# Attention and mixture of experts on one core: low part of a unit and shift of a later one change places on VectorE

## The chip, the cores and the metric

The kernel runs on one core of one Trainium2 chip. The metric is device time in microseconds (us). The engines are TensorE (PE in the profile; its weight loads PEld), VectorE (DVE), ScalarE (ACT), GpSimd (POOL) and SyncE (SP), each with its own queue of instructions.

## What is computed

The input is one sequence of 4096 tokens of 256 features, float32. A transformer block before normalisation runs over it: causal attention with one head, and a mixture of 8 experts of which each token takes the best 2.

```
x = x + attn(layernorm(x))          # Q, K, V = x Wq^T, x Wk^T, x Wv^T
                                    # softmax(causal(Q K^T / 16)) V Wo^T
x = x + moe(layernorm(x))           # per token: top 2 of softmax(x Wg), weights made to sum to 1
                                    # expert e: relu(x W1[e] + b1[e]) W2[e] + b2[e]
```

## The kernel before

Every float32 product is made of three TensorE products: a number is split into a high part, which ScalarE rounds, and a low part, the remainder, which VectorE makes as original minus high part. high·high, high·low and low·high are summed.

Attention goes by pairs of token tiles, 256 queries at a time. A block b (0 to 15) is one such pair of queries, and a unit (b,i), i from 0 to b, is the block against one pair of key tiles; unit (b,0) is the diagonal one, where the causal mask is added, and is 384 columns wide instead of 512. There are 136 units. The code runs over steps s. Step s makes the scores of unit s on TensorE (`scores`); the products of probabilities and values (`weigh_values`) come later, since the maximum of the whole block has to be known first:

```
LEAD, SUB_AHEAD, EXP_AHEAD, LOW_AHEAD = 5, 3, 2, 1
steps.append(max(last(b) + LEAD, steps[-1] + 1 if steps else 0))   # PV_STEP, the product step of unit u
def unit_ahead(s, ahead):
    return PV_AT.get(s + ahead)
```

`last(b)` is the step of the block's last scores. The products of block b so begin at step last(b) + 5, and one step without a product stands between the products of two blocks. A unit passes through the engines like this:

1. ScalarE copies the scores out of PSUM into a slot of `ring` (`save_scores`, L691).
2. VectorE takes a running maximum over the units of the block (`running_max`, L888). At the block's last unit it is folded into `block_max` (L896), TensorE transposes that (`transpose_max`, L488), VectorE reduces it (`max_of_queries`, L900), TensorE spreads it (`spread_max`, L494), and ScalarE copies it to `max_all` (`save_max`, L697).
3. Three steps before the unit's product, VectorE subtracts `max_all` in place (`shift`, L914; for the diagonal unit L909 and L910). Only the first unit of a block has to wait for `max_all`.
4. Two steps before, ScalarE takes the exponential (`exps`, L701), which waits for the shift.
5. One step before, ScalarE rounds it to `p_hi` (`p_high`, L707), which waits for the exponential and for the product two units earlier, whose buffer it takes, and VectorE makes `ring_lo` (`p_low`, one of the uses of L844), which waits for `p_hi`.
6. TensorE waits for `p_low` and runs the products L512, L514 and L516.

Each engine runs its queue in the order of the code. On VectorE one step is, in order: `attention_out` of a block whose products have ended (L923 to L946: division by the sum, residual, statistics), the low parts of values, queries and x (L844), `choose` and `slots` for the routing of a finished block (L956 to L983), `max_of_queries`, the two calls that the change touches, `running_max`, statistics of later x, and near the end of attention the low parts of W1. On ScalarE one step is: the high parts of values, queries and x, `save_max`, `p_high`, `save_scores`, `exps`, normalisation of finished rows (L714) and of later x (L669), and the high part of W1 (L728). GpSimd computes the scale factors of the normalisations and the ranks of the routing, and scatters finished rows to their expert's list in DRAM (L1268). SyncE loads and stores; its wait for the shift of the last unit (`sp.wait_ge(shifted, NU)`, L372), ahead of the load of b1, stands in its queue behind the store of the last block's `x1`.

After the attention the rows are read back by expert, and two products per tile of rows follow.

Of the kernel before, what the change touches and what calls it, by code (L numbers as in the profile page):

```python
# [35 lines left out]
LEAD, SUB_AHEAD, EXP_AHEAD, LOW_AHEAD = 5, 3, 2, 1  # L36
# [10 lines left out]
def last(b):  # L47
    return first(b) + b
# [44 lines left out]
def moe_block(nc, x, wq, wk, wv, wo, wg, w1, b1, w2, b2, out):  # L93
# [4 lines left out]
    with es:  # L98
# [165 lines left out]
        def at_step(steps, s):  # L264
            return [n for n, at_s in enumerate(steps) if at_s == s]

        def unit_ahead(s, ahead):
            return PV_AT.get(s + ahead)
# [12 lines left out]
        def width(u):  # L281
            return 3 * P if UNITS[u][1] == 0 else 4 * P

        def slot(u):
            return ring[:, SLOT[u], 0:width(u)]
# [31 lines left out]
        def to3(ap, n):  # L317
            return ap.rearrange("p (c n) -> p c n", n=n)
# [521 lines left out]
        def _(dve):  # L840
            V = nc.vector

            def low(dst, src, high):
                return V.tensor_tensor(dst, src, high.bitcast(F32), ALU.subtract)  # L844
# [13 lines left out]
            def xt_low(p, src):  # L858
                dve.wait_ge(xt_hi_done, p + 1)
                low(xt_lo[:, :, toks(p)], to3(src, 2 * P), xt_hi[:, :, toks(p)]).then_inc(xt_done, 1)  # L860

            def v_low(p):
                dve.wait_ge(v_hi_done, p + 1)
                low(v_lo[:, 2 * p:2 * p + 2], ps_v[:, :, 0:VL], v_hi[:, 2 * p:2 * p + 2, 0:VL]).then_inc(v_done, 1)

            def q_low(p):
                dve.wait_ge(q_hi_done, p + 1)
                low(q_lo[:, p % 2], to3(ps_x, 2 * P), q_hi[:, p % 2]).then_inc(q_done, 1)
# [29 lines left out]
            def max_of_queries(b):  # L898
                dve.wait_ge(max_t_ps, b + 1)
                V.tensor_reduce(q_max[:], to3(ps_m[:, 0:2 * P], P), AX.X, ALU.max).then_inc(q_max_done, 1)  # L900

            def shift(u):
                b, i = UNITS[u]
                if i == 0:
                    dve.wait_ge(max_all_done, b + 1)
                    dve.wait_ge(block_max_done, b + 1)
                    apart(dve)
                    m = max_all[:]
                    V.tensor_tensor(slot(u)[:, 0:2 * P], slot(u)[:, 0:2 * P], m, ALU.subtract)  # L909
                    ins = V.tensor_tensor(slot(u)[:, 2 * P:3 * P], slot(u)[:, 2 * P:3 * P], m[:, P:2 * P],  # L910
                                          ALU.subtract)
                else:
                    m = max_all[:, None, :].to_broadcast([P, 2, 2 * P])
                    ins = V.tensor_tensor(to3(slot(u), 2 * P), to3(slot(u), 2 * P), m, ALU.subtract)  # L914
                ins.then_inc(shifted, 1)

            def p_low(u):
                dve.wait_ge(p_hi_done, u + 1)
                low(ring_lo[:, SLOT[u], 0:width(u)], slot(u), p_hi[:, u % 2, 0:width(u)]).then_inc(p_done, 1)

            def attention_out(b):
                dve.wait_ge(pv_done, last(b) + 1)
                V.reciprocal(inv_sum[:], ps_o[:, :, VL:VL + 1]).then_inc(inv_done, 1)  # L923
                dve.wait_ge(inv_done, b + 1)
                dve.wait_ge(res_loaded, 16 * (b + 1))
                if b > 0:
                    dve.wait_ge(x1_stored, 16 * b)
                    dve.wait_ge(x2_ready, 2 * b)
                apart(dve)
                for k in range(2):  # L930
                    V.scalar_tensor_tensor(x1[:, k], ps_o[:, k, 0:D], inv_sum[:, k], x_res[:, k], ALU.mult, ALU.add  # L931
                                           ).then_inc(x1_done, 1)

                for k in range(2):
                    ins = V.scalar_tensor_tensor(logit[:, k], ps_o[:, k, D:VL], inv_sum[:, k], x_logit[:, 2 * b + k],
                                                 ALU.mult, ALU.add)
                ins.then_inc(logit_ready, 1)
                for k in range(2):
                    dve.wait_ge(x1_done, 2 * b + k + 1)
                    V.bn_stats(stat2[:, k], x1[:, k]).then_inc(x1_stats1, 1)  # L940
                dve.wait_ge(x1_stats1, 2 * b + 2)
                if b > 0:
                    dve.wait_ge(x1_scaled, b)
                apart(dve)
                for k in range(2):
                    ins = V.bn_aggr(mv2[:, k], stat2[:, k])  # L946
                ins.then_inc(x1_stats, 1)

            def choose(b):
                dve.wait_ge(logit_ready, b + 1)  # L950
                if b > 0:
                    dve.wait_ge(hot_ready, b)
                    dve.wait_ge(row_ready, b)
                apart(dve)
                for k in range(2):
                    ins = V.max(top[:, k], logit[:, k])  # L956
                ins.then_inc(top_chain, 1)
                dve.wait_ge(top_chain, 3 * b + 1)
                apart(dve)
                for k in range(2):  # L960
                    ins = V.max_index(top_i[:, k], top[:, k], logit[:, k])
                ins.then_inc(top_chain, 1)
                V.tensor_tensor(top_gap[:], top[:, :, 1], top[:, :, 0], ALU.subtract).then_inc(gap_ready, 1)
                dve.wait_ge(top_chain, 3 * b + 2)
                apart(dve)
                V.tensor_copy(top_f[:], top_i[:, :, 0:2]).then_inc(top_chain, 1)
                dve.wait_ge(top_chain, 3 * b + 3)
                apart(dve)
                V.tensor_tensor(hot[:], iota_e[:, None, None, :].to_broadcast([P, 2, 2, E]),
                                top_f[:, :, :, None].to_broadcast([P, 2, 2, E]), ALU.is_equal).then_inc(top_ready, 1)  # L970

            def slots(b):
                dve.wait_ge(rank_ps, b + 1)
                dve.wait_ge(ex_ready, b + 1)
                if b > 0:
                    dve.wait_ge(row_ready, b)
                apart(dve)
                V.tensor_tensor(junk[:], ps_rank.rearrange("p (k e) -> p k e", e=E)[:, :, None, :].to_broadcast([P, 2, 2, E]),
                                hot[:], ALU.mult).then_inc(slot_chain, 1)
                V.tensor_scalar(den[:, 0], ex[:], 1.0, None, ALU.add).then_inc(slot_chain, 1)  # L980
                dve.wait_ge(slot_chain, 2 * b + 2)
                V.tensor_reduce(slot_f[:], junk[:], AX.X, ALU.add)
                V.reciprocal(den[:, 1], den[:, 0]).then_inc(slots_ready, 1)  # L983
# [5 lines left out]
            def w2_low(i):  # L989
                e = W2_ORDER[i]  # L990
                dve.wait_ge(w2_hi_done, i + 1)
                low(w2_lo[:, e, 0:HC * D], w2_lo[:, e, 0:HC * D].bitcast(F32), w2_hi[:, e, 0:HC * D]).then_inc(w2_done, 1)
# [24 lines left out]
            for s in range(END):  # L1017
                for b in at_step(OUT_STEP, s):
                    attention_out(b)
                for p in at_step(V_STEP, s):  # L1020
                    v_low(p)
                for p in at_step(Q_STEP, s):
                    q_low(p)
                for p in at_step(T_STEP, s):
                    xt_low(p, ps_x)
                for b in at_step(L_STEP, s):
                    choose(b)
                    if b == NP2 - 1:
                        w2_low(0)
                for b in at_step(R_STEP, s):  # L1030
                    slots(b)
                for b in range(NP2):
                    if s == last(b) + 1:
                        max_of_queries(b)
                u = unit_ahead(s, SUB_AHEAD)
                if u is not None:
                    shift(u)
                u = unit_ahead(s, LOW_AHEAD)
                if u is not None:
                    p_low(u)  # L1040
                if s < NU:
                    running_max(s)
                for p in at_step(T_STEP, s):
                    if p + 2 < NP2:
                        x_statistics(p + 2)
                for e in at_step(W1_STEP, s - W1_WAIT):
                    w1_low(e)
# [275 lines left out]
```

## Time and profile before

| | |
|---|---|
| median of 3 runs | 809.68 us (808.25 to 811.67) |
| profiled execution | 813.24 us, of which the profile's span is 811.5 us |
| TensorE busy | 735.4 us, 91% of the span |
| VectorE busy | 566.3 us, 70% |
| ScalarE busy | 416.5 us, 51% |
| GpSimd busy | 300.5 us, 37% |
| attention | to about 525 us of the span, the experts after it |

A row of a timeline gives the start in us from the span's start, the duration in us, the engine, the line of the kernel, what is written from what, and in square brackets the idle time of the engine before it with what ended that. A row of the waits says which engine at which line waited for which, with total, number and longest. Instructions of one engine overlap a little, so one can start just before the end of the one ahead of it.

### The profile page before, as it was taken

The numbers are of one execution on the slowest core, as the hardware profiler recorded it, in microseconds if no ns is written. First come the engines' busy times: TensorE is split into PE (matmuls) and PEld (weight loads), VectorE is DVE, ScalarE is ACT, GpSimd is POOL, SyncE is SP. The second block draws the span as 40 slices with busy tenths as digits, with TensorE's granted clock in tenths as the row PEclk, the third lists the DMA queues.
The fourth block names the chain that finished last, engine by engine and source line by source line (L and its number), as shares of the span: only waits on it lengthen the run. The fifth ranks groups of instructions, "written<-read, shape, count | busy, mean of one in ns | idle before, by whom it ended". The sixth has DMA issues, their size and how long they took to land.

```text
span 811.5 us, 18238 instructions
## 1 busy us (share of the span) xinstructions
PE 735.4 (91%) x5523; PEld 698.1 (86%) x5524; DVE 566.3 (70%) x1403; ACT 416.5 (51%) x837; POOL 300.5 (37%) x446
## 2 busy tenths in 40 slices
PE   6888898998999999999999997808999999999995
PEld 5888898998999999999999996707988998899994
DVE  3687777876768686767676888657666666666663
ACT  3656556664556575656565775632343434433342
POOL 6125564343235050414050503131444444444444
PEclk9999999998999999999999998958999999999998
DMA  6001221111111010000010431672444444444443
GB/s 214 34 28 53 66 80 63 37 60 40 40 40 41 15 53 27 28 27 27 18 38 1 157 105 56 204 262 47 80 79 72 74 75 78 77 70 75 77 74 40
DMA packets 46113, 55.43 MB, mean 68 GB/s; under 512 B 4832, under 2 KB 41440, under 8 KB 45792
## 3 DMA queue, kind: packets, MB, share of 16 engines
q1 hardware_dynamic: 31088, 34.63, 14.2%
q0 software_dynamic: 13568, 18.90, 12.9%
q10 hardware_dynamic: 1392, 1.07, 0.4%
q8 instruction: 36, 0.59, 0.3%
q14 instruction: 29, 0.24, 0.1%
HBM read 30.43 MB, written 24.15 MB: 67 GB/s over the span
## 4 chain that ended last, share of the span: by engine, by line
PE 76%; DVE 11%; issue 3%; ACT 3%; DMA 2%; POOL 2%; ACTq 1%; DVEq 0%; POOLq 0%; SPq 0%
PE ps L424 46%; PE ps L512 8%; PE ps L516 7%; PE ps L514 7%; PE ps L626 4%; PE ps L602 2%; DVE ring_lo L844 2%; DVE x L931 2%; DVE stat L940 1%; DVE pair_max L888 1%; DMA w_lo<-in_L_ffn_W 1%; POOL xg_rows L1268 1%; DVE ring L914 1%; DMA wg_sb<-in_L_ffn_Wg 1%; DVE w_lo L844 1%
## 5 line engine op out<-in xcount | busy, mean ns | idle before, releaser
L512 PE MATMUL ps<-v_hi,p_hi 128*128 128x266 f32 x528 | 159.3, 302 | 19.2 <-DVE ring_lo L844 18.7
L1292 POOL DMA_INDIRECT out<-y_sb,xf x71 | 110.5, 1557 | 157.0 <-ACT y_sb L815 124.4
L424 PE MATMUL ps<-q_hi,xt_hi 128*128 128x256 f32 (+1 forms) x544 | 155.0, 285 | 0.1
L424 PE MATMUL ps<-q_lo,xt_hi 128*128 128x256 f32 (+1 forms) x544 | 153.6, 282 | 0.0
L424 PE MATMUL ps<-q_hi,xt_lo 128*128 128x256 f32 (+1 forms) x544 | 153.4, 282 | 0.0
L516 PE MATMUL ps<-v_hi,ring_lo 128*128 128x266 f32 x528 | 152.8, 289 | 0.0
L514 PE MATMUL ps<-v_lo,p_hi 128*128 128x264 f32 x528 | 152.4, 289 | 0.0
L512 PEld LDWEIGHTS ps<-v_hi,p_hi 128*128 128x128 f32 x528 | 101.5, 192 | 24.8 <-issue 17.8
L691 ACT COPY ring<-ps 128x512 f32<-128x512 f32 (+1 forms) x136 | 77.9, 573 | 68.5 <-PE ps L424 68.5
L424 PEld LDWEIGHTS ps<-q_hi,xt_hi 128*128 128x128 f32 x544 | 103.8, 191 | 0.3 <-ACT ring L691 0.3
L424 PEld LDWEIGHTS ps<-q_lo,xt_hi 128*128 128x128 f32 x544 | 103.9, 191 | 0.0
L424 PEld LDWEIGHTS ps<-q_hi,xt_lo 128*128 128x128 f32 x544 | 103.8, 191 | 0.0
L844 DVE TENSOR_TENSOR ring_lo<-ring,p_hi 128x512 fp32r<-128x512 f32 (+1 forms) x136 | 91.2, 670 | 17.9 <-ACT p_hi L707 17.9
L514 PEld LDWEIGHTS ps<-v_lo,p_hi 128*128 128x128 f32 x528 | 102.7, 195 | 0.0
L516 PEld LDWEIGHTS ps<-v_hi,ring_lo 128*128 128x128 f32 x528 | 101.9, 193 | 0.0
L707 ACT CAST p_hi<-ring 128x512 fp32r<-128x512 f32 (+1 forms) x136 | 82.6, 607 | 29.5 <-PE ps L516 28.7
L806 ACT ACTIVATE ht_hi<-ps 128x512 fp32r<-128x512 f32 x71 | 42.4, 598 | 106.0 <-PE ps L626 106.0
L888 DVE TENSOR_TENSOR pair_max<-ring,pair_max 128x512 f32<-128x512 f32 x105 | 72.5, 690 | 29.5 <-ACT ring L691 29.1
L1228 POOL TENSOR_SCALAR x_var<-mv 128x2 f32<-128x2 f32 x16 | 6.6, 413 | 220.0 <-DVE mv L946 219.9
L701 ACT ACTIVATE ring<-ring 128x512 f32<-128x512 f32 (+1 forms) x136 | 84.5, 621 | 3.0 <-DVE ring L914 2.8
L424 PE MATMUL ps<-w_hi,ht_hi 128*128 x284 | 85.6, 301 | 0.1
L1268 POOL DMA_INDIRECT xg_rows<-rows,slot_i x64 | 72.6, 1135 | 27.4 <-issue 14.0
(187 smaller groups left out, 1687.6 us busy)
## 6 DMA issues: line engine op xcount, KB each, us to landing
xf<-xg_rows SPq DMA_DIRECT2D x71, 130.0 KB, 2.3
w_lo<-in_L_ffn_W SPq DMA_DIRECT2D x16, 512.0 KB, 3.8
x_res<-in_L_attn_in_features SPq DMA_DIRECT2D x16, 256.0 KB, 2.9
out<-x SPq DMA_DIRECT2D x16, 256.0 KB, 2.2
ring<-in_L_attn_in_features SPq DMA_DIRECT2D x8, 256.0 KB, 2.8
b_sb<-in_L_ffn_b SPq DMA_DIRECT2D x1, 2048.0 KB, 7.2
x_early<-in_L_attn_in_features SPq DMA_DIRECT2D x6, 256.0 KB, 6.6
out<-y_sb,xf POOLq DMA_INDIRECT x71, 3.8
```

The source lines that it names most:

```text
L424: ins = nc.tensor.matmul(dst, a, b, start=start and k == 0, stop=stop and k == n - 1, skip_group_check=not check)
L512: nc.tensor.matmul(ps_o[:, j], hi, v_hi[:, kt], start=i == 0 and n == 0, stop=False, skip_group_check=True)
L514: nc.tensor.matmul(ps_o[:, j, 0:VL], hi, v_lo[:, kt], start=False, stop=False, skip_group_check=True)
L516: ins = nc.tensor.matmul(ps_o[:, j], lo, v_hi[:, kt], start=False, stop=end, skip_group_check=True)
L691: copy(slot(u), ps_s[:, u % 2, 0:width(u)]).then_inc(scores_saved, 1)
L701: nc.scalar.activation(slot(u), slot(u), ACT.Exp, scale=SCALE).then_inc(exp_done, 1)
L707: copy(p_hi[:, u % 2, 0:width(u)], slot(u)).then_inc(p_hi_done, 1)
L806: nc.scalar.activation(ht_hi[:, u % 2].rearrange("p c n -> p (c n)"), ps[:, 4 + u % 2, :], ACT.Relu).then_inc(ht_hi_done, 1)
L844: return V.tensor_tensor(dst, src, high.bitcast(F32), ALU.subtract)
L888: ins = V.tensor_tensor(pair_max[:], to3(slot(u), 2 * P), so_far, ALU.max)
L1268: G.indirect_dma_start(out=xg, out_offset=bass.IndirectOffsetOnAxis(ap=slot_i[:, j, c:c + 1].bitcast(U32), axis=0), in_=rows[:, j, :], in_ ...
L1292: G.indirect_dma_start(out=out, out_offset=bass.IndirectOffsetOnAxis(ap=xf[:, u, C_TOK:C_TOK + 1].bitcast(U32), axis=0), in_=y_sb[:, u], i ...
```

## The change

In VectorE's loop over the steps the two calls change places: first the low part of the unit whose product comes in the next step, then the shift of the unit whose product comes three steps on. Waits, operands and buffers of both are as before, and so is everything else in the loop and on the other engines.

```diff
                 for b in range(NP2):
                     if s == last(b) + 1:
                         max_of_queries(b)
+                u = unit_ahead(s, LOW_AHEAD)
+                if u is not None:
+                    p_low(u)
                 u = unit_ahead(s, SUB_AHEAD)
                 if u is not None:
                     shift(u)
-                u = unit_ahead(s, LOW_AHEAD)
-                if u is not None:
-                    p_low(u)
                 if s < NU:
                     running_max(s)
```

## Rows read from the trace of the kernel before

**Rows 1.** the page, part 1: busy us, share and instructions of each engine
```profile
PE 735.4 (91%) x5523; PEld 698.1 (86%) x5524; DVE 566.3 (70%) x1403; ACT 416.5 (51%) x837; POOL 300.5 (37%) x446
```

**Rows 2.** waits: engine, line, releaser, us in total, times, longest us
```profile
PE ps L512 <- DVE ring_lo L844: 18.7, 20, 4.0
DVE ring_lo L844 <- ACT p_hi L707: 17.9, 42, 4.4
```

**Rows 3.** timeline, start of block 11's products: start us, us, engine, line, instruction, idle before
```profile
319.93 0.51 ACT L707 CAST p_hi<-ring 128x384 fp32r<-128x384 f32 x1
...
322.74 0.66 DVE L914 TENSOR_TENSOR ring<-ring,max_all 128x512 f32<-128x512 f32 x1
323.32 0.55 DVE L844 TENSOR_TENSOR ring_lo<-ring,p_hi 128x384 fp32r<-128x384 f32 x1
...
324.01 0.36 PE L512 MATMUL ps<-v_hi,p_hi 128*128 128x266 f32 x1 [0.85 <-DVE ring_lo L844]
```

**Rows 4.** timeline of TensorE: first product of unit (10,0)
```profile
286.41 0.36 PE L512 MATMUL ps<-v_hi,p_hi 128*128 128x266 f32 x1 [0.42 <-DVE ring_lo L844]
```

**Rows 5.** timeline of VectorE: a running maximum of the long stretch
```profile
336.76 0.69 DVE L888 TENSOR_TENSOR pair_max<-ring,pair_max 128x512 f32<-128x512 f32 x1 [0.65 <-ACT ring L691]
```

**Rows 6.** timeline, ScalarE and VectorE: steps with a new max_all, blocks 0 and 2
```profile
46.55 0.52 ACT L707 CAST p_hi<-ring 128x384 fp32r<-128x384 f32 x1
46.79 0.43 DVE L909 TENSOR_TENSOR ring<-ring,max_all 128x256 f32<-128x256 f32 x1 [0.85 <-ACT max_all L697]
...
76.14 0.62 ACT L707 CAST p_hi<-ring 128x512 fp32r<-128x512 f32 x1
76.37 0.42 DVE L909 TENSOR_TENSOR ring<-ring,max_all 128x256 f32<-128x256 f32 x1 [0.85 <-ACT max_all L697]
```

**Rows 7.** chain that ended last, 78 to 80 us: start us, us, what
```profile
78.84 0.47 POOL rows L1252
```

**Rows 8.** timeline of VectorE: running maximum after block 6's new max_all
```profile
174.70 0.69 DVE L888 TENSOR_TENSOR pair_max<-ring,pair_max 128x512 f32<-128x512 f32 x1 [0.61 <-ACT ring L691]
```

**Rows 9.** timeline of TensorE: transposes of the block maximum at 88 us
```profile
88.33 0.44 PE L488 MATMUL ps<-ident,block_max 128*128 128x128 f32 x2 [1.06 <-DVE block_max L896]
```

**Rows 10.** timeline of ScalarE: the normalisation at 121 us
```profile
121.65 0.60 ACT L669 ACTIVATE ring<-ring,x_bias,x_rstd 128x256 f32<-128x256 f32 x1 [2.90 <-POOL x_bias L1205]
```

**Rows 11.** timeline of VectorE and TensorE, 184 to 200 us
```profile
184.97 0.69 DVE L844 TENSOR_TENSOR xt_lo<-ps,xt_hi 128x512 fp32r<-128x512 f32 x1 [0.45 <-ACT xt_hi L675]
...
197.44 0.69 DVE L844 TENSOR_TENSOR ring_lo<-ring,p_hi 128x512 fp32r<-128x512 f32 x1 [4.39 <-ACT p_hi L707]
...
199.32 0.69 PE L488 MATMUL ps<-ident,block_max 128*128 128x128 f32 x2 [3.28 <-DVE block_max L896]
```

**Rows 12.** timeline of VectorE and TensorE: unit (8,3)
```profile
224.50 0.69 DVE L844 TENSOR_TENSOR ring_lo<-ring,p_hi 128x512 fp32r<-128x512 f32 x1 [0.84 <-ACT p_hi L707]
225.45 0.29 PE L512 MATMUL ps<-v_hi,p_hi 128*128 128x266 f32 x1
```

**Rows 13.** timeline of ScalarE and VectorE at the start of block 15's products
```profile
487.55 0.62 ACT L707 CAST p_hi<-ring 128x512 fp32r<-128x512 f32 x1
487.78 0.42 DVE L909 TENSOR_TENSOR ring<-ring,max_all 128x256 f32<-128x256 f32 x1
...
488.44 0.52 ACT L701 ACTIVATE ring<-ring 128x384 f32<-128x384 f32 x1 [0.27 <-DVE ring L910]
...
489.94 1.22 DVE L844 TENSOR_TENSOR w_lo<-w_lo,w_hi 128x1024 fp32r<-128x1024 f32 x1 [0.32 <-ACT w_hi L728]
```

**Rows 14.** timeline of VectorE and ScalarE among the last 13 units
```profile
507.42 0.69 DVE L844 TENSOR_TENSOR ring_lo<-ring,p_hi 128x512 fp32r<-128x512 f32 x1 [0.40 <-ACT p_hi L707]
...
508.83 0.63 ACT L701 ACTIVATE ring<-ring 128x512 f32<-128x512 f32 x1
```

**Rows 15.** stretches: from:to us, busy (instructions) per engine, granted clock, DMA
```profile
199.30:206.00 6.70, 6.68 (x33) 6.68 (x34) 1.91 (x5) 1.26 (x3) 0.00 (x0) 0.54 0.01 2
206.00:212.00 6.00, 6.00 (x52) 6.00 (x51) 4.12 (x9) 2.90 (x6) 0.00 (x0) 1.00 0.00 1
```

## The prediction

> **What bounds the kernel now.** I read the busy shares first: TensorE is busy 91% of the span, VectorE 70% [rows 1]. Time can therefore only come from what TensorE waits for, so the table of waits came next: at the head of a unit's value products (L512) it waits 20 times for `ring_lo`, the tile that `p_low` writes, 18.7 us in all [rows 2]. Then I went through the timeline of all engines, unit by unit, and asked of each of these stalls what stands ahead of `p_low` on VectorE. The same table shows the other side: 42 times `p_low` itself waits for ScalarE's `p_hi` [rows 2], and there the shift, which now runs ahead of that wait, will come to stand behind it. All times below are shifts against the profiled execution, 813.24 us with a span of 811.5; it lies 3.56 us above the median of the runs shown, 809.68, to which the sum is carried over at the end.
>
> **The change part by part.** Nothing is added or removed. Per step two VectorE instructions swap places, `p_low` of the next unit and `shift` of the unit three product steps on. No DMA and no other queue is touched.
>
> *The gain.* When a block of queries ends, VectorE runs `attention_out`, then the shift, then `p_low` of the next block's first unit (b,0). In block 11 `p_hi` was there at 320.44 (319.93 and 0.51 long), the shift started at 322.74, `p_low` only at 323.32, and TensorE stood 0.85 us [rows 3]. With `p_low` at 322.74 TensorE starts 322.74 − 323.32 = −0.58 us. What is ahead on VectorE hangs on TensorE's last product of the old block, so this repeats per block: units (4,0), (6,0), (7,0), (9,0) and (11,0) to (14,0), eight stalls of 0.85 or 0.86, each long enough for the whole 0.58; (3,0) and (5,0) stand longer. At (10,0) and (8,0) the stall is 0.42 [rows 4]; I take 0.5 there, between 0.42 and 0.58. The unit after it, where it waits too, moves along and gives nothing more. A second wait could only bring the bounds 0 and 0.58 for each; I take the full 0.58, since `p_hi` is over 2 us early.
>
> *The steps in between.* In the long stretches the shift now lands behind a `p_low` that waits for `p_hi`. The running maximum behind both still has 0.65 us of waiting for its scores [rows 5], about what a shift takes of the queue (0.58 from its start to the next in [rows 3], below rounded to 0.6). Cost: nothing, and up to 0.6 a block end if that cover is gone.
>
> *Steps with a new maximum.* When `max_all` arrives, the shift could start at once, but `p_hi` is made after `max_all` on ScalarE. In block 2 the shift starts at 76.37 and `p_hi` ends at 76.76, so VectorE would now stand from 76.37 to about 76.79: 0.42 later for all behind it. In block 0, where VectorE is the chain (running maximum, `attention_out`, `xt_low`), the same two are 46.79 and 47.07, and with the same 0.03 it is 0.31 [rows 6]. In block 2 the `slots` behind it feed POOL, and this is on the chain that ended last [rows 7]. So +0.31 + 0.42 = **+0.73 us** by block 3. In the later blocks the next running maximum waits 0.61 us anyway [rows 8], which swallows the 0.42.
>
> *Where a gain is given back.* The running sum, earlier negative:
> (3,0): −0.58, but soon TensorE waits for `block_max`, which has the same VectorE work ahead of it in either order [rows 9]. Sum +0.73.
> (4,0): −0.58, lost at (5,0): the way there leads over POOL's scatters to ScalarE, which waits 2.90 us for POOL [rows 10], and that chain began on VectorE before the gain.
> (5,0): −0.58 from that chain; sum +0.15. (6,0): −0.58; sum −0.43.
> (7,0): −0.58 at TensorE. Then `xt_low`, which waited 0.45 for ScalarE, can come only 0.45 earlier, which hands −0.88 to POOL's chain. That ends with `p_low` waiting 4.39 us for `p_hi`, and TensorE waiting for `block_max` behind it [rows 11]. Before, the shift was done in that wait; now it follows it and holds the maximum up by 0.6. Sum −0.28.
> (8,0): −0.5. Three units on, `p_low` waits for a `p_hi` that hangs on the older chain, and TensorE starts only 0.26 us after it (225.45 against 225.19) [rows 12]; about 0.3 is returned. Sum −0.48.
> (9,0) to (14,0): five times −0.58 and once −0.5, −3.4; TensorE is otherwise fed in time there. Sum −3.88.
> Block 15: here no scores keep ScalarE back. The shift of (15,0) starts at 487.78 but `p_hi` ends at 488.17; behind `p_low` the shift ends some 1.0 later (0.42 of waiting and 0.60 of `p_low`), `exps` waited for it already, then ScalarE's split of W1 and VectorE's low part of it, and `attention_out` behind that [rows 13]. +1.02 − 0.60 for the swap at (15,0) = +0.42. Sum **−3.46**.
> The last 13 units: `p_low` of one waits 0.40 for `p_hi` and starts at 507.42. A shift behind it would run from 508.02 to 508.70; `exps` of that unit starts at 508.83 [rows 14]. Nothing, 0.13 in hand; beyond it ScalarE would slip. SP's wait for the last shift stands behind the store of the last `x1`, which needs the last product, so it hides a later shift. All else follows the last product.
>
> Sum: −3.5 us, 809.7 against 813.24, on the median **806.2 us** (−0.43%). A change under 0.5%, 4.05 us, cannot be told from none by measurements of this kernel.
>
> *The clock.* After TensorE's stall before 199.3 the granted clock was 0.54 of full, the lower level of 1.2 GHz for most of it, and 33 matmuls took 6.70 us; right after, at 1.00, 52 took 6.00 [rows 15]. Such a stretch costs 6.70 − 33 × 6.00 / 52 = 2.9 us. My sum makes that stall 0.6 longer and leaves the other long ones about as they are, so I change nothing for it, with ends of one such stretch more or less.
> The Trainium skill (TensorE: Matmul & The Clock Gate, Part 1) says that throttled is the default and that activity releases it. By that rule the longer stall could add a stretch; the trace agrees so far as the low clock follows stalls.
>
> **The rivals.**
> *Nothing is given back.* If the waits of blocks 3, 4, 7, 8 and 15 move with TensorE and the early ones are covered, twelve gains of 0.58 stay: −7.0, 802.7 us. For it: all twelve stalls are there. Against it: rows 9 to 13 show waits with other anchors.
> *The later gains go too.* If in blocks 9 to 14 a wait on POOL or ScalarE ends last once TensorE is early, as in block 8, −3.4 is lost: 809.6 us. Against it: TensorE shows next to no idle time there beside these stalls.
> *The clock.* One low stretch more: 806.2 + 2.9 = 809.1 us.
> *Slower.* The parked `p_low` holds the shift, and so the block's maximum, at every block end as after 197.44: 13 further ends of 0.6, +7.8, 814.0 us. It decides where the cover of 0.65 falls under 0.6. Against it: the cover is there, if barely.
>
> **How the numbers follow.** Forecast 0.55, its own range 804.7 to 807.7 (the (8,0) return, the 0.6 and the 0.42 each being possibly off); nothing given back 0.15; later gains lost 0.15; clock 0.11; slower 0.04. Under 805.6 lie two fifths of the forecast and the first rival: 0.22 + 0.15 = 0.37 faster. Slower by over 0.5%: 0.04; between: 0.59. The range from 802.6 to 809.7 leaves out the slower case and the outer parts of the others.
>
> **What would show it.** Right: the stall at (11,0) falls from 0.85 to about 0.27 and `p_low` follows `attention_out` directly; the wait for `p_hi` at 197.44 is followed by a shift and TensorE's wait for `block_max` there grows; in block 2 `p_low` waits some 0.4; the wait of `exps` in block 15 grows by about 1.0. Wrong: new waits at L512 in blocks 9 to 14, a running maximum that no longer waits for its scores in the long stretches, or another number of low-clock stretches.

## The result

Over 20 runs each, the changed kernel has a median of 808.25 us (806.70 to 812.53) and the kernel before 810.82 us (808.25 to 813.41). The ratio is 0.9972 with a 95% interval from 0.9962 to 0.9983: 2.3 us less (0.0028 × 810.82), where 3.5 were forecast. The change has the forecast's sign and two thirds of its size, and lies within the 0.5% that I counted as no change. Against 809.68, the median of three runs from which the forecast counted, 808.25 is 1.4 us less, and it is 2.0 above the forecast 806.2.

The profiled execution of the changed kernel took 808.25 us, with a span of 806.5.

The page, part 1, of the kernel after: the same work as before [rows 1].
```profile
PE 734.8 (91%) x5523; PEld 697.6 (86%) x5524; DVE 566.2 (70%) x1403; ACT 416.6 (52%) x837; POOL 295.7 (37%) x446
```

The waits of the kernel after (engine, line, releaser, us in total, times, longest us):
```profile
DVE ring_lo L844 <- ACT p_hi L707: 51.3, 57, 5.0
...
PE ps L512 <- DVE ring_lo L844: 11.2, 17, 4.5
...
DVE pair_max L888 <- ACT ring L691: 5.6, 12, 2.9
```
The last of these before:
```profile
DVE pair_max L888 <- ACT ring L691: 29.1, 43, 2.9
```
TensorE's wait at the head of the products fell from 18.7 to 11.2 us, and `p_low`'s wait for `p_hi` rose from 17.9 to 51.3 [rows 2]. The running maximum's wait for its scores, of which [rows 5] shows one, fell from 29.1 to 5.6: VectorE now does its waiting one place earlier.

**How the two traces are laid over each other.** The two executions differ by 3.3 us before the change can act. The first transpose of a block maximum is a common mark in each. Timeline of TensorE, before and then after (start us, us):
```profile
32.66 0.41 PE L488 MATMUL ps<-ident,block_max 128*128 128x128 f32 x2
```
```profile
29.34 0.41 PE L488 MATMUL ps<-ident,block_max 128*128 128x128 f32 x2
```
I counted the start of each unit's first product from this mark in both, and write the difference as it changes from unit to unit; "(3,2) +2.77" means that 2.77 us were lost between the unit before and unit (3,2). Everything below in this form is worked out from such pairs of L512 rows. At the end of the attention the profiled execution stands at −1.2 us.

**The gains.** Timeline of the kernel after, start of block 11's products (as [rows 3]):
```profile
316.69 0.51 ACT L707 CAST p_hi<-ring 128x384 fp32r<-128x384 f32 x1
...
319.50 0.53 DVE L844 TENSOR_TENSOR ring_lo<-ring,p_hi 128x384 fp32r<-128x384 f32 x1
319.95 0.68 DVE L914 TENSOR_TENSOR ring<-ring,max_all 128x512 f32<-128x512 f32 x1
...
320.17 0.36 PE L512 MATMUL ps<-v_hi,p_hi 128*128 128x266 f32 x1 [0.25 <-DVE ring_lo L844]
```
`p_low` stands right behind `attention_out`, and the stall is 0.25 instead of 0.85. The shifts are −0.60 at (4,0), (6,0), (7,0) and (9,0), −0.60 or −0.61 at (11,0) to (14,0). At (8,0) and (10,0), −0.58 and −0.57 come and are lost again one unit on: (8,1) +0.59, (10,1) +0.58.

**The losses.** (1,0) +0.50 after (0,0) −0.20; (3,2) +2.77; (14,14) and (15,0) together +0.43; (15,3) +0.68. Block 7 has +0.51 at (7,5) and −1.04 at (7,6).

At block 0's new maximum (ScalarE, VectorE, then TensorE behind `xt_low`; after):
```profile
43.25 0.52 ACT L707 CAST p_hi<-ring 128x384 fp32r<-128x384 f32 x1
...
43.80 0.56 DVE L844 TENSOR_TENSOR ring_lo<-ring,p_hi 128x384 fp32r<-128x384 f32 x1 [1.16 <-ACT p_hi L707]
...
44.28 0.42 DVE L909 TENSOR_TENSOR ring<-ring,max_all 128x256 f32<-128x256 f32 x1
...
50.23 0.53 PE L424 MATMUL ps<-ring_lo,xt_hi 128*128 128x272 f32 x2 [2.37 <-DVE xt_lo L844]
```
VectorE waits 1.16 instead of 0.85 [rows 6] (at block 2's, 1.27 instead of 0.85), and TensorE's wait for `xt_lo` behind it grows, from 1.87 (at 53.26 before).

GpSimd's chain behind block 2's maximum, timeline of GpSimd and ScalarE. Before:
```profile
80.66 1.12 POOL L1268 DMA_INDIRECT xg_rows<-rows,slot_i  x1 [0.79 <-POOL rows L1259]
82.08 0.96 POOL L1268 DMA_INDIRECT xg_rows<-rows,slot_i  x1 [0.30 <-issue]
83.35 1.04 POOL L1268 DMA_INDIRECT xg_rows<-rows,slot_i  x1 [0.30 <-DVE mv L946]
84.69 0.96 POOL L1268 DMA_INDIRECT xg_rows<-rows,slot_i  x1 [0.30 <-issue]
...
88.03 1.09 ACT L714 ACTIVATE rows<-x,x_bias,x_rstd 128x256 f32<-128x256 f32 x2 [3.38 <-POOL x_bias L1233]
```
After:
```profile
76.25 0.47 POOL L1252 TENSOR_TENSOR rows<-ex,den 128x2 f32<-128x2 f32 x1 [1.39 <-DVE den L983]
76.67 0.65 POOL L1254 COPY rows<-top_f 128x2 f32<-128x2 f32 x1
...
78.53 1.12 POOL L1268 DMA_INDIRECT xg_rows<-rows,slot_i  x1 [0.79 <-POOL rows L1259]
79.95 1.23 POOL L1268 DMA_INDIRECT xg_rows<-rows,slot_i  x1 [0.30 <-DVE mv L946]
81.49 0.96 POOL L1268 DMA_INDIRECT xg_rows<-rows,slot_i  x1 [0.30 <-issue]
82.75 1.43 POOL L1268 DMA_INDIRECT xg_rows<-rows,slot_i  x1 [0.30 <-issue]
...
86.28 1.09 ACT L714 ACTIVATE rows<-x,x_bias,x_rstd 128x256 f32<-128x256 f32 x2 [4.64 <-POOL x_bias L1233]
```
Counted from the mark, the chain starts 0.73 later (76.25 − 29.34 against 78.84 − 32.66 [rows 7]): exactly the forecast's +0.73. But the normalisation behind it starts 1.57 later (86.28 − 29.34 against 88.03 − 32.66): GpSimd's own instructions took longer, the scatters 4.74 instead of 4.08 us in all and the copy at L1254 0.65 instead of 0.18; of these 1.13 us, some 0.3 came back in the short instructions behind them. Behind that the clock falls. Stretches of the kernel after and then of before (from:to us, us, busy (instructions) of PE, PEld, DVE, ACT, POOL, granted clock, DMA):
```profile
86.00:92.80 6.80, 5.67 (x26) 5.36 (x25) 3.29 (x9) 4.04 (x11) 1.49 (x7) 0.50 0.00 0
92.80:99.00 6.20, 6.15 (x53) 5.97 (x53) 3.97 (x11) 3.36 (x8) 2.82 (x10) 1.00 0.01 3
```
```profile
88.00:94.80 6.80, 5.56 (x44) 5.17 (x45) 4.44 (x12) 4.86 (x12) 1.71 (x6) 1.00 0.00 0
```
Where 44 matmuls ran at the full clock, 26 ran at the lower level of 1.2 GHz.

Block 15, VectorE, ScalarE and TensorE, after (as [rows 13]):
```profile
482.48 0.69 DVE L844 TENSOR_TENSOR ring_lo<-ring,p_hi 128x512 fp32r<-128x512 f32 x1 [0.46 <-ACT p_hi L707]
...
483.43 0.29 DVE L910 TENSOR_TENSOR ring<-ring,max_all 128x128 f32<-128x128 f32 x1
483.75 0.53 ACT L701 ACTIVATE ring<-ring 128x384 f32<-128x384 f32 x1 [1.30 <-DVE ring L910]
...
489.45 0.56 PE L512 MATMUL ps<-v_hi,p_hi 128*128 128x266 f32 x1 [4.49 <-DVE ring_lo L844]
```
`exps` waits 1.30 instead of 0.27, the +1.0 of the forecast, and TensorE stands 4.49. The low clock then lasts longer than before (after, then before):
```profile
488.70:499.00 10.30, 8.44 (x38) 8.05 (x39) 7.56 (x24) 4.34 (x10) 5.40 (x12) 0.50 0.15 46
```
```profile
495.60:502.40 6.80, 5.02 (x25) 4.61 (x24) 4.44 (x19) 3.61 (x8) 2.65 (x6) 0.50 0.01 2
```

### The profile page after: what moved, and what is told of

Its sections match the earlier page's. It is cut to its first block, busy times and chain, and to the rows that moved or that the text cites. A ratio compares the mean times of both kernels' runs of the same rounds, so it can differ in the third digit from the quotient of the medians.

```text
span 806.5 us, 18238 instructions
## 1 busy us (share of the span) xinstructions
PE 734.8 (91%) x5523; PEld 697.6 (86%) x5524; DVE 566.2 (70%) x1403; ACT 416.6 (52%) x837; POOL 295.7 (37%) x446
## 4 chain that ended last, share of the span: by engine, by line
PE 75%; DVE 12%; issue 4%; ACT 3%; POOL 2%; DMA 2%; ACTq 1%; DVEq 0%; POOLq 0%; SPq 0%
PE ps L424 46%; PE ps L512 7%; PE ps L516 7%; PE ps L514 7%; PE ps L626 4%; PE ps L602 2%; DVE x L931 2%; DVE pair_max L888 2%; DVE ring L914 1%; POOL xg_rows L1268 1%; DVE stat L940 1%; DVE ring_lo L844 1%; DMA w_lo<-in_L_ffn_W 1%; DMA wg_sb<-in_L_ffn_Wg 1%; DVE xt_lo L844 1%
## 5 line engine op out<-in xcount | busy, mean ns | idle before, releaser
L512 PE MATMUL ps<-v_hi,p_hi 128*128 128x266 f32 x528 | 159.8, 303 | 11.8 <-DVE ring_lo L844 11.2
L844 DVE TENSOR_TENSOR ring_lo<-ring,p_hi 128x512 fp32r<-128x512 f32 (+1 forms) x136 | 91.1, 670 | 51.5 <-ACT p_hi L707 51.3
L512 PEld LDWEIGHTS ps<-v_hi,p_hi 128*128 128x128 f32 x528 | 102.1, 193 | 17.1 <-issue 10.9
L914 DVE TENSOR_TENSOR ring<-ring,max_all 128x512 f32<-128x512 f32 x120 | 82.2, 685 | 0.0
```

What stands on the lines that cost most here:

```text
L512: nc.tensor.matmul(ps_o[:, j], hi, v_hi[:, kt], start=i == 0 and n == 0, stop=False, skip_group_check=True)
```

## The experiments

The theory: the swap gains 0.6 at the head of a block, and the steps with a new maximum, where `p_low` waits for a `p_hi` that ScalarE makes only after `max_all`, take much of it back, more than the +0.73 and +1.02 of the forecast. The rival: those steps cost what was forecast, and the gains leak away elsewhere (behind `xt_low`, or in the long stretches). All experiments choose for each step whether the pair is swapped:

```diff
+                u_low, u_sub = unit_ahead(s, LOW_AHEAD), unit_ahead(s, SUB_AHEAD)
+                swap = ...
+                for u, step in ((u_low, p_low), (u_sub, shift)) if swap else ((u_sub, shift), (u_low, p_low)):
+                    if u is not None:
+                        step(u)
```

The names in the table are those of the paragraphs below it. It has, for each, the shift against the kernel before, counted from the mark, of the normalisation behind GpSimd's chain (L714), and of the products of (3,2), of (14,13) and of (15,5). The ratio is that of the runs. In the profiled executions the mark itself comes at 29.3 to 30.3 us (the change, e1, e2, e3, e6, e11) or at 32.0 to 32.7 (the kernel before and the other six), so the columns compare executions that did not begin alike.

| kernel | L714 | (3,2) | (14,13) | (15,5) | ratio (95%) |
|---|---|---|---|---|---|
| the change | +1.57 | +2.90 | −2.40 | −1.26 | 0.9972 (0.9962 to 0.9983) |
| e1_first | −0.03 | −0.03 | −1.92 | −1.94 | 0.9991 (0.9975 to 1.0006) |
| e2_rest | +1.63 | +2.56 | −1.32 | −0.27 | 0.9994 (0.9983 to 1.0005) |
| e3_not_max | −0.05 | −0.06 | −5.68 | −6.44 | 0.9924 (0.9905 to 0.9944) |
| e4_late | +0.98 | +1.01 | −5.93 | −4.79 | 0.9960 (0.9947 to 0.9973) |
| e5_max_only | +0.99 | +1.20 | +0.31 | +2.09 | 1.0028 (1.0015 to 1.0040) |
| e6_early_kept | −0.05 | −0.05 | −5.35 | −4.23 | 0.9944 (0.9923 to 0.9964) |
| e7_late_kept | +0.93 | +0.97 | −5.49 | −6.71 | 0.9942 (0.9922 to 0.9962) |
| e8_best | +0.49 | +0.47 | −6.31 | −6.91 | 0.9915 (0.9894 to 0.9936) |
| e9_keep_1 | +1.26 | +2.56 | −2.72 | −1.55 | 0.9967 (0.9948 to 0.9986) |
| e10_keep_3 | +1.34 | +1.34 | −3.15 | −3.32 | 0.9971 (0.9958 to 0.9984) |
| e11_keep_4 | −0.10 | −0.12 | −5.38 | −6.31 | 0.9932 (0.9915 to 0.9949) |

### The parts of the swap

**Only where the gain is:** (e1_first) the step whose `p_low` is of a unit (b,0).
```diff
+                swap = u_low is not None and u_low > 0 and UNITS[u_low][1] == 0
```


> Only the 15 swaps at the first unit (b,0) of a block are made, b from 1 on (there p_low comes right behind attention_out); at all other steps the shift stays ahead. Theory A (a queue of costs and gains: each swap pays or costs at its own step): the gains stay, of 0.6 us in blocks 5, 6, 9, 11 to 14 and 15 and some 0.45 handed through POOL's chain in block 7, none in blocks 8 and 10, and no cost elsewhere: about -5 us against the kernel before, ratio 0.993 to 0.995; TensorE's wait at (15,0) falls instead of growing, and block 2 shows no wait of p_low. Rival B (the other swaps are free, the whole change measured is the gain, what is missing went into the clock): the same as the whole change, ratio 0.997.


Measured: 810.78 against 812.08 us, no difference that can be told. I missed this one. The timeline of VectorE and TensorE, block 11:
```profile
318.14 0.52 DVE L844 TENSOR_TENSOR ring_lo<-ring,p_hi 128x384 fp32r<-128x384 f32 x1
...
320.98 0.69 DVE L914 TENSOR_TENSOR ring<-ring,max_all 128x512 f32<-128x512 f32 x1
321.58 0.69 DVE L844 TENSOR_TENSOR ring_lo<-ring,p_hi 128x512 fp32r<-128x512 f32 x1
```
```profile
318.81 0.36 PE L512 MATMUL ps<-v_hi,p_hi 128*128 128x266 f32 x1 [0.24 <-DVE ring_lo L844]
322.32 0.39 PE L512 MATMUL ps<-v_hi,p_hi 128*128 128x266 f32 x1 [0.74 <-DVE ring_lo L844]
```
The stall at (11,0) falls to 0.24, but at (11,1), where the shift is ahead again, TensorE waits 0.74. So (b,0) −0.6 is followed by (b,1) +0.6 in every block from 6 to 15, except in 8 and 10, where (b,1) loses 0.59 for the reason below. The 0.6 is kept only if the next unit is swapped too. The −1.94 in the table is for the most part −1.04 at (7,6), which is no effect of the swap (see block 7 below), and −0.70 in block 5.

**All swaps but those.** (e2_rest)
```diff
+                swap = not (u_low is not None and u_low > 0 and UNITS[u_low][1] == 0)
```


> The complement: all swaps but those 15. Theory A: only costs are left, 0.7 to 1.3 us in blocks 0 and 2, about 0.6 at the end of block 8's scores (behind unit (7,5)), 1.0 at block 15: +2.3 to +2.9 us, ratio 1.003 (1.001 to 1.005). Rival B: ratio 1.000, and the times of the units in block 15 do not move against those of block 14.


Measured: 811.09 against 812.08 us. The losses are those of the change, +2.56 by (3,2) and +1.05 from (14,13) to (15,5), at the places that theory A named, the early ones above its 0.7 to 1.3; against them stand −0.3 to −0.6 at (b,1) of several blocks, which I had not expected, so that its ratio of 1.003 missed. By the times neither half alone can be told from nothing, and both together bring 0.28%; the sum of the halves, 0.15%, is not far enough from that to say whether they add up.

**The whole change but the steps with a new maximum** (e3_not_max), the 15 steps whose shift is of a unit (b,0).
```diff
+                swap = not (u_sub is not None and UNITS[u_sub][1] == 0)
```


> The whole change, except that at the 15 steps with a new max_all (shift of a unit (b,0)) the shift stays ahead. Theory A: the costs of blocks 0 and 2 and of block 15 are gone, 1.7 to 2.3 us, so about -4.3 us against the kernel before, ratio 0.994 to 0.996; POOL's chain of block 2 starts 0.42 earlier than with the whole change, and the wait of exps at (15,0) is back at 0.27. Rival B: as the whole change, ratio 0.997.


Measured: 805.32 against 812.08 us, ratio 0.9924; better than expected. The timeline of ScalarE and then of TensorE at block 15:
```profile
479.92 0.52 ACT L701 ACTIVATE ring<-ring 128x384 f32<-128x384 f32 x1 [0.27 <-DVE ring L910]
```
```profile
485.63 0.36 PE L512 MATMUL ps<-v_hi,p_hi 128*128 128x266 f32 x1 [3.36 <-DVE ring_lo L844]
```
`exps` waits 0.27 as before, TensorE stands 3.36 instead of 4.49, and nothing is lost by (3,2). The rival falls: outside the steps with a new maximum the swap brings 6.4 us in the trace and 6.2 by the runs. Against the change's 2.3, the 15 steps took 3.9 us back, where the forecast charged 0.73 and 1.02.

**Those 15 steps alone.** (e5_max_only)
```diff
+                swap = u_sub is not None and UNITS[u_sub][1] == 0
```


> The complement of e3_not_max: only the 15 swaps at steps with a new max_all. Theory A (the gains are at (b,0) with (b,1), the costs at the steps with a new maximum, and there in blocks 0 to 3 and 15 alone): nothing is gained, 0.3 us is lost in block 0, 1.2 or more on POOL's chain of block 2, 1.0 to 1.1 at (15,0), up to 1.5 for a low-clock stretch: +2.5 to +4.5 us against the kernel before, ratio 1.003 to 1.0055; the units of blocks 4 to 14 keep their distances. Rival C (what e3 regained came from its other low-clock stretches, as they fell): ratio 0.999 to 1.001.


Measured: 814.48 against 812.52 us, +0.28%, slower. This is the price by itself, and its sign is shown; its size is a little under the 1.003 to 1.0055 expected.

### Where in those steps the price lies

**The early ones kept as before** (e6_early_kept: shifts of (1,0), (2,0), (3,0)), **or the last one** (e7_late_kept: of (15,0)):
```diff
+                swap = not (u_sub is not None and UNITS[u_sub][1] == 0 and UNITS[u_sub][0] <= 3)
```


> The whole change, with the shift left ahead at the three steps with the new max_all of blocks 1, 2 and 3. Theory A: the costs of blocks 0 and 2 are gone, POOL's chain from slots to the normalised rows is back from 10.0 to about 9.2 us, that of block 15 stays: 1.6 to 2.9 us less than the whole change, ratio against the kernel before 0.9935 to 0.995. Rival C: as the whole change, 0.997.


```diff
+                swap = not (u_sub is not None and UNITS[u_sub] == (15, 0))
```


> The whole change, with the shift left ahead at the one step with the new max_all of block 15. Theory A: exps of (15,0) waits 0.27 again instead of 1.30, (15,0) starts about 1.1 us earlier against (14,13), and the low-clock stretch after it is about 6.8 long instead of 10.3, which gives another 0.6: 1.5 to 1.8 us less than the whole change, ratio 0.995. Rival C: 0.997, with the low stretch as long as with the whole change.


Measured: 807.22 and 807.08 against 812.52 us; by the ratios, each brings back 0.3% (2.3 and 2.4 us), with intervals that just reach that of the change. In the traces, keeping the early ones saves 2.95 us by (3,2), and keeping the last one turns +1.14 from (14,13) to (15,5) into −1.22, a difference of 2.4.

**The four of them together, the eleven between swapped.** (e11_keep_4)
```diff
+                swap = not (u_sub is not None and UNITS[u_sub] in [(1, 0), (2, 0), (3, 0), (15, 0)])
```


> Whole change, but the shift stays ahead at four of the max_all steps alone: those of (1,0), (2,0), (3,0) and (15,0). The eleven steps between are swapped. The prediction's step that there the wait of the next running maximum swallows the 0.42: as with all fifteen kept, ratio about 0.992, gains of 0.60 at (9,0) and (11,0) to (15,0). Rival (these steps cost too): above 0.995, with products of later blocks that start later than with all fifteen kept.


Measured: 805.04 against 810.69 us, ratio 0.9932, with an interval clear of the change's; by the traces −6.31 at (15,5) against −6.44 with all fifteen kept. The steps between cost nothing that can be seen: the running maximum's wait there covers them, as forecast.

**One of the two early ones kept at a time** (e9_keep_1, e10_keep_3).
```diff
+                swap = not (u_sub is not None and UNITS[u_sub] in [(1, 0)])
```


> Whole change, but the shift of unit (1,0) stays ahead of p_low: the first of the two early max_all steps (the prediction's block 0) is as before. Theory A (most of the early cost arises at the step with the shift of (3,0), in GpSimd's chain behind it): only the 0.3 of the first step comes back; GpSimd's rows at 78 us start 0.31 earlier than with the whole change, the loss at (3,2) stays above 1 us; ratio about 0.997. Rival B (the first step's longer wait of TensorE is what costs, by the low clock it leads to): the loss at (3,2) falls with it and the ratio is about 0.995.


```diff
+                swap = not (u_sub is not None and UNITS[u_sub] in [(3, 0)])
```


> Whole change, but the shift of unit (3,0) stays ahead of p_low: the second early max_all step (the prediction's block 2) is as before, the first one is swapped. Theory A: the product of (1,0) still comes 0.3 late, the loss at (3,2) falls from 2.8 to at most 0.8 us; ratio about 0.995. Rival B: the early loss stays above 1.5 us; ratio about 0.997.


Measured: 807.74 and 809.35 against 810.69 us; ratios 0.9967 and 0.9971, neither to be told from the whole change. The first is as its theory A had it. The second is as neither had it: the loss at (3,2) is gone (−0.80 there), but by then 1.34 us are lost all the same, all of it ahead of (3,2). In the traces, swapping either of the two is enough for a loss. The step with the shift of (2,0) is swapped in both; its share was not measured by itself, but in e9 GpSimd's chain starts 0.42 late by the mark (78.85), the wait of block 2's step alone. The first kernel's GpSimd and ScalarE, and its clock:
```profile
82.55 1.23 POOL L1267 DMA_INDIRECT xg_rows<-rows,slot_i  x1 [0.30 <-DVE mv L946]
84.08 0.96 POOL L1267 DMA_INDIRECT xg_rows<-rows,slot_i  x1 [0.30 <-issue]
85.35 1.43 POOL L1267 DMA_INDIRECT xg_rows<-rows,slot_i  x1 [0.31 <-issue]
...
88.88 1.09 ACT L714 ACTIVATE rows<-x,x_bias,x_rstd 128x256 f32<-128x256 f32 x2 [4.64 <-POOL x_bias L1232]
```
```profile
88.20:95.00 6.80, 5.54 (x27) 5.23 (x26) 3.29 (x9) 3.65 (x10) 1.55 (x7) 0.53 0.00 0
```
The second's TensorE behind block 0's maximum, and its clock:
```profile
53.05 0.52 PE L424 MATMUL ps<-ring_lo,xt_hi 128*128 128x272 f32 x2 [2.36 <-DVE xt_lo L844]
```
```profile
54.40:57.80 3.40, 3.40 (x18) 3.40 (x18) 1.89 (x6) 0.92 (x4) 1.50 (x5) 0.54 0.00 0
```
In the first, GpSimd's scatters are long, as in the change, and a low stretch of 6.8 us follows. In the second, TensorE's longer wait is followed by a low stretch at 54 us, and the chain starts later: 80.01 in this trace, 1.63 later than before by the mark. The long scatters do not belong to the swap of block 2's step as such: in e4, e5 and e7, where all early steps are swapped and the low stretch at 54 us is there, the chain starts 1.23 to 1.29 late and the four scatters take 4.2 us. In both, what is lost by (3,2) is what the normalisation was late (the table's second column), plus 1.3 where the low stretch of 6.8 us lies there: 2.56 − 1.26 here, 2.90 − 1.57 in the change, 1.34 − 1.34 without it.

### The returned gains of blocks 8 and 10

In the change, unit (8,1) waits for its values (VectorE and TensorE, after):
```profile
212.84 0.69 DVE L844 TENSOR_TENSOR xt_lo<-ps,xt_hi 128x512 fp32r<-128x512 f32 x1
```
```profile
213.59 0.52 PE L424 MATMUL ps<-ring_lo,xt_hi 128*128 128x272 f32 x2 [0.37 <-DVE xt_lo L844]
```
`xt_low` stands behind `attention_out`, `p_low`, shift and running maximum in either order, so TensorE's early start runs into it. To test that, the shift of these two steps was moved behind `xt_low` (e4_late; the rest swapped as in the change):
```diff
+            def late(s):
+                u = unit_ahead(s, LOW_AHEAD)
+                return s > 20 and u is not None and UNITS[u][1] == 0 and s + 1 in T_STEP
...
                 for p in at_step(T_STEP, s):
                     xt_low(p, ps_x)
+                if late(s - 1):
+                    shift(unit_ahead(s - 1, SUB_AHEAD))
...
+                if u_sub is not None and not late(s):
+                    shift(u_sub)
```


> The whole change, and in blocks 8 and 10 the shift that follows p_low of (b,0) is moved on behind xt_low of the next step. Theory A: in these blocks the gain of 0.6 at (b,0) was handed back at the values of the next step, which wait for xt_low, with the shift ahead of it; now (8,1) and (10,1) keep the 0.58, -1.2 us more than the whole change, ratio against the kernel before about 0.9955. Rival: the gain is handed back there by something else (scores, POOL): the units (8,1) and (10,1) stay where the whole change has them, ratio 0.997.


Measured: 808.23 against 812.08 us, ratio 0.9960. The losses at (8,1) and (10,1) are gone. Block 10 keeps its 0.57; block 8 loses 0.59 one unit later, at (8,2), behind an `exps` that now waits 0.73 for the moved shift:
```profile
213.32 0.63 ACT L701 ACTIVATE ring<-ring 128x512 f32<-128x512 f32 x1 [0.73 <-DVE ring L914]
```
So `xt_low` is what is late next in both, but the gain stays in block 10 alone. The ratio's interval reaches into that of the change: the 0.6 is shown by the trace, not by the times.

**The best of these together** (e8_best): the shift ahead in all 15 steps with a new maximum, and block 10's behind `xt_low` (`late` is now true for unit (10,0) alone).
```diff
+                swap = not (u_sub is not None and UNITS[u_sub][1] == 0)
...
+                    if u is not None and not (step is shift and late(s)):
```


> e3_not_max with the shift of (10,2) moved on behind xt_low of the next step. Theory A: e3's time less the 0.6 us that (10,1) hands back there: ratio against the kernel before about 0.9917 where e3 had 0.9924. Rival: the moved shift makes exps late and the 0.6 is lost at (10,2), as in block 8 of e4: ratio as e3.


Measured: 805.44 against 812.52 us, ratio 0.9915. Block 10 keeps its 0.57; the times can't tell this kernel from the one with the 15 steps alone (0.9924). Both beat the kernel before and the change.

## Why the prediction was right and wrong

**The gain, right.** The eight stalls of 0.85 gave 0.59 to 0.61 each, and blocks 4 and 5 together −0.50, where the sum had −0.58. The cover in the long stretches held, if barely, as the prediction said. Timeline of VectorE in block 11, after:
```profile
331.58 0.69 DVE L844 TENSOR_TENSOR ring_lo<-ring,p_hi 128x512 fp32r<-128x512 f32 x1 [0.86 <-ACT p_hi L707]
332.19 0.69 DVE L914 TENSOR_TENSOR ring<-ring,max_all 128x512 f32<-128x512 f32 x1
332.92 0.69 DVE L888 TENSOR_TENSOR pair_max<-ring,pair_max 128x512 f32<-128x512 f32 x1
```
Of the 0.65 of [rows 5] some 0.1 is left between shift and running maximum. The slower rival, which decided just there, did not come. The running maximum's wait is nearly used up (29.1 to 5.6 us), which the prediction had named a sign of being wrong; it cost nothing that can be seen. One sentence is wrong as it stands: that the unit after (b,0) "moves along" holds because it is swapped too, as the kernel with only the (b,0) swaps shows.

**(3,0) returned, right:** −0.65, then +0.47 at the next unit, where TensorE's wait for `block_max` is 1.52 instead of 1.06 [rows 9].

**Steps with a new maximum, the term mis-sized.** This is the step that failed: the prediction charged +0.73 for the early ones and +1.02 for block 15, and by the runs the 15 steps took back 3.9 us. +0.73 by block 3 was right for VectorE and for the start of GpSimd's chain (+0.73). At TensorE the early steps took 2.9 in the profiled execution and, by the times with them kept, 2.3. I costed the wait and left out that the chain's own instructions can lengthen when they come at another moment, and that a stall of TensorE grows behind it (1.87 to 2.37 at 50 us) with the clock at stake. One profile does not give the size: with the same early steps swapped, (3,2) stands 2.56 late in e2 and 0.97 to 1.20 in e4, e5 and e7. And 0.5 of it can come without any swap: e8 has the order of e3 up to block 10, and stands at +0.47 there where e3 has −0.06.

**Block 7, size off the other way.** +0.15 was forecast for the block: −0.45 handed on and +0.60 for the parked shift. (7,0) gave −0.60 and (7,5) took +0.51, with `p_low` parked 4.99 and TensorE's wait for `block_max` at 3.95 instead of 3.28, as the forecast wanted [rows 11]. Then (7,6) gave −1.04: in this execution the low stretch there lasted from 198.6 to 202.0, half of that before [rows 15]. That is luck and no gain of the swap: e1 and e5, which swap nothing from (7,1) to (7,6), show −1.04 and −1.05 there, and ten of the twelve other kernels have the stretch of 3.4 us. The one profile of the kernel before has a long one.
```profile
195.39 0.69 DVE L844 TENSOR_TENSOR ring_lo<-ring,p_hi 128x512 fp32r<-128x512 f32 x1 [4.99 <-ACT p_hi L707]
```
```profile
198.60:202.00 3.40, 3.40 (x18) 3.40 (x17) 1.53 (x4) 0.00 (x0) 0.00 (x0) 0.50 0.02 5
```

**Blocks 8 and 10, the term mis-sized.** −0.2 and −0.5 were forecast, 0 came from each: I named what is late next at (8,3), where nothing was lost, and nothing at (10,0). It was `xt_low`, one unit on, in both.

**Block 15.** +0.42 was forecast, and +0.43 came by (15,0). Then (15,3) took +0.68, as the low stretch was 10.3 us long instead of 6.8. That belongs to the clock.

**The clock, the term set to zero.** "Leaves the other long ones about as they are" was wrong: the swap lengthens TensorE's stalls at 50 us (1.87 to 2.37) and at 489 (3.95 to 4.49). The lower level held for 6.8 us at 86 and 3.5 longer at 489; against that, 3.4 less at 199. What brought the stretch at 86 stays open: the wait of 1.52 for `block_max` ahead of it does not explain it, since e1, e3, e6, e8 and e11 have 1.52 to 1.61 there and the full clock behind it. The rival of one low stretch more (809.1 us, a change of −0.6 against 809.7) named the mechanism but not that it has more than one place. The bound for it, 2.9 for 6.7 us, was above what came: 1.3 for 6.8 us at 86, where TensorE would have been idle for part of it anyway.

**The tail, right.** `p_low` at 506.07, the shift from 506.68 to 507.37, and `exps` at 507.55: 0.18 in hand, 0.13 was forecast.

**In sum.** In the profiled execution the forecast's −3.46 became −1.2. The differences: early steps +2.2 (2.9 against 0.73), blocks 8 and 10 +0.7, the stretch at 489 +0.7, block 7 −1.3, together +2.3. Without the luck of block 7 the profiled execution would stand at −0.2; but its early steps are the dearest of the five that have them. The 20 runs put the change at −2.3; low stretches differ from execution to execution, and one pair of profiles does not give the mean.

## What to carry to other kernels

Swapping two steps of an in-order queue gains where the first of them stood ahead of one that was needed, and costs where the one put first has to wait: sort the steps by which case they are, and make the order depend on it. Here the same edit brings 0.76% with the 15 waiting steps left as they were, and 0.28% with them. For each stall that is shortened, ask for the next instruction on the fed engine's queue what its own releaser is, one unit on, before the gain is booked.

## What was not expected of the hardware

**GpSimd's times depend on the moment.** The same four scatters took 0.96 to 1.50 us each, and a copy of two columns 0.18 or 0.65. The long ones of the change (79.95 and 82.75) begin beside runs of two-input VectorE instructions. The Trainium skill (SBUF — State Buffer, Who interferes with whom) says that a VectorE instruction with two SBUF inputs contends with a GpSimd instruction that reads SBUF. The copy that grew from 0.18 to 0.65 beside a running maximum agrees. But a scatter that began 0.01 us after a shift took 0.96 in the kernel with the early steps kept (e6, 81.03), and one that began 0.02 after a shift took 1.50 in the best kernel (e8, 83.32). What decides was not settled.

**The low clock after a stall comes or not.** Behind the wait of 2.36 to 2.38 us for `xt_lo` near 50 us, four profiled kernels (e4, e5, e7 and e10) show a low stretch of 3.4 us, and the change and e2 show none; the seven with a wait of 1.87 to 1.89 there show none either. In the four the mark comes at 32.0 to 32.4 us, in the change and e2 at 29.3 and 29.9; whether that decides, six profiles can't tell. At block 15, six of the seven profiled kernels with that step swapped have the stretch of 10.3 us and one (e10) has 6.8; those with the step as before all have about 6.8. So at these two places a longer stall goes with more low clock, though not each time.
